# A selective-scan layer with a feed-forward block: both ends of the program rewritten, VectorE taking the first tile's convolution and splits, and the last three tiles' feed-forward part given buffers of its own

## The diff under test

At the start, tile 0's convolution, its sums and the splits of its rows are computed by VectorE instead of GpSimd. VectorE's set-up is reordered: the selectors and the constants of the feed-forward part are built later, between the first tile's steps. Tile 0's rows are stored and read back in two groups with semaphores of their own. The loads of the A rows and of the late weights move behind later input tiles, and for the first tiles ScalarE's instructions stand at other places in the iteration, with one table set for silu and sine loaded by hand. TensorE spreads the first step's row earlier.

At the end, the loops stop at the last tile and a closing part in each engine takes the rest. The last three tiles get separate buffers for the sine term (in parts of `dA`, which the scan has left), separate PSUM banks for their products, and work in halves of 512 columns; VectorE takes the rounding of the turns, half of the scaling and adding, and the last normalisations; GpSimd has the other half. The last output tile is stored by two queues.

```diff
+            def first_rows():
+
+                for i in range(2):
+                    sp_.wait_ge((s_sl, s_sx)[i], SPLITS)
+                    for q in range(3):
+                        sp_.dma_start(row_store[0, q, i].rearrange("b s i -> s b i"),
+                                      parts[:, i, q, :]).then_inc(m_first_parts[i], 16)
+                for i in range(2):
+                    sp_.wait_ge(m_first_parts[i], 16 * 3)
+                    for q in range(3):
+                        row = 32 * q + N + B * i
+                        sp_.dma_start(rw[row:row + B, 0, :, :], row_store[0, q, i]).then_inc(m_first_rows[i], 16)
 
...
-                    if 2 <= j.tile(8) < 4:
+                    if 4 <= j.tile(8) < 6:
                         load_a_rows(j.slot(8, 2))
-                    if j.tile(8) == 4:
+                    if j.tile(8) == 5:
                         load_more_weights()
...
                             pe.wait_ge(s_set["dve"], CONSTANTS)
                             T.matmul(Y[:, 0:2 * N], bc[0:N, :], lb[0:N, 0:2 * N], start=True, stop=True).then_inc(s_set["pe"], 1)
-                    if t < TS - 1 and j.on(0):
+                    if t == 14 and j.tile(0) == LAST:
+                        first_down(j, (0, 1, 2))
+                    if t < TS - 1 and j.on(0) and j.tile(0) + t > 0:
                         spread_x(j, 0, t + 1)
                     if t == TS - 1 and j.on(1):
-                        spread_x(j, 1, 0)
+                        spread_x(j, 1, 0 if j.tile(1) > 0 else 1)
...
+                    if t == 10 and j.tile(1) == 0:
+                        spread_x(j, 1, 0)
...
+            def closing():
+                a, b, c = LAST - 2, LAST - 1, LAST
+
+                def down(outp, k, blocks):
+                    for m in blocks:
+                        last = T.matmul(outp, t_kf[k][:, m, :], wf2[:, m, :], start=(m == 0), stop=(m == MF - 1))
+                    if blocks[-1] == MF - 1:
+                        last.then_inc(t_w2[k], 1)
+
+                c_products(Tiles(None, c), 0, 3)
+                ffn_down(Tiles(None, c), -3, (4,))
+                pe.wait_ge(s_v, TILES)
+                pe.wait_ge(s_r1, b + 1)
+                for m in range(MI):
+                    last = T.transpose(G2[:, P * m:P * (m + 1)], v[:, P * m:P * (m + 1)], ident)
+                last.then_inc(s_vT, 1)
+                ffn_down(Tiles(None, c), -3, (5,))
+                pe.wait_ge(s_vTe, TILES)
+                out_proj(Tiles(None, c), 0, (0, 1, 2, 3))
+                ffn_down(Tiles(None, c), -3, (6, 7))
+                pe.wait_ge(s_x1, b + 1)
+                pe.wait_ge(s_xkTe, TILES)
+                for k in range(MH):
+                    last = T.transpose(G0[:, P * k:P * (k + 1)], x1[:, P * k:P * (k + 1)], ident)
+                last.then_inc(s_x1T, 1)
+                pe.wait_ge(t_act[a], 1)
+                pe.wait_ge(s_ah, 2 * TS * TILES)
+                down(X[0][:, 0:H], a, (0, 1))
+                pe.wait_ge(s_x1Te, b + 1)
+                pe.wait_ge(s_p1, PAIRS * TILES)
+                up(E[:, 0:I], wf1, 0, 0, 4, x1T).then_inc(t_hm[b], 1)
+                pe.wait_ge(t_x1, 1)
+                pe.wait_ge(s_r1, TILES)
+                for k in range(MH):
+                    last = T.transpose(G2[:, P * k:P * (k + 1)], x1[:, P * k:P * (k + 1)], ident)
+                last.then_inc(s_x1T, 1)
+                up(E[:, I:2 * I], wf1, 0, 4, 8, x1T).then_inc(t_hm[b], 1)
+                pe.wait_ge(s_x1Te, TILES)
+                pe.wait_ge(s_r2, LAST - 2)
+                up(G1[:, :], wf1, 0, 0, 4, xT).then_inc(t_hm[c], 1)
+                up(G0[:, :], wf1, 0, 4, 8, xT).then_inc(t_hm[c], 1)
+                down(X[0][:, 0:H], a, (2, 3))
+                pe.wait_ge(t_act[a], 2)
+                down(X[0][:, 0:H], a, (4, 5, 6, 7))
+                pe.wait_ge(t_act[b], 1)
+                down(Y[:, 0:H], b, (0, 1, 2, 3))
+                pe.wait_ge(t_act[b], 2)
+                down(Y[:, 0:H], b, (4, 5, 6, 7))
+                pe.wait_ge(t_act[c], 1)
+                down(G2[:, 0:H], c, (0, 1, 2, 3))
+                pe.wait_ge(t_act[c], 2)
+                down(G2[:, 0:H], c, (4, 5, 6, 7))
+
+            iterations(body, TILES)
+            closing()
...
-                    act.wait_ge(s_cc, j.count(k + 3, CONVS))
-                    act.wait_ge(s_cbm, j.count(k - 1))
                     if j.tile(k + 3) == 0:
+                        tables(SILU_SIN_SET)
                         act.wait_ge(s_set["dve"], CONSTANTS)
                         S.activation(tt[:, 3, :], tt[:, 1, :], ACT.Sin, scale=SIN_SCALE).then_inc(s_set["act"], 1)
                         S.activation(tt[:, 4, :], tt[:, 2, :], ACT.Sin, scale=SIN_SCALE).then_inc(s_set["act"], 1)
+                    act.wait_ge(s_cc, j.count(k + 3, CONVS))
+                    act.wait_ge(s_cbm, j.count(k - 1))
...
-                    if t == 6:
+                    if t == (9 if j.tile(2) == 0 else 6):
                         silus_and_sine(j, 0)
...
-                    if t == 12 and j.on(1):
+                    if t == (9 if j.tile(1) == 0 else 12) and j.on(1):
...
-                    if t == 15:
+                    if t == (13 if j.tile(3) == 0 else 8 if j.tile(1) == 0 else 15) and j.tile(0) < LAST:
                         rstds(j, 0)
-                    if t == 15 and j.on(1):
+                    if t == (11 if j.tile(1) == 0 else 15) and j.on(1):
                         decays(j, 1, 2)
...
+            def closing():
+                a, b, c = LAST - 2, LAST - 1, LAST
+
+                def sine(k, h):
+                    S.activation(t_kf[k][:, HALVES[h], :], t_kr[k][:, HALVES[h], :], ACT.Sin,
+                                 scale=SIN_SCALE).then_inc(t_sin[k], 1)
+
+                def relu(k, h):
+                    act.wait_ge((t_qv, t_qp)[h == BY_POOL[k]][k], 2)
+                    half = t_kf[k][:, HALVES[h], :]
+                    S.activation(half, half, ACT.Relu).then_inc(t_act[k], 1)
+
...
+                act.wait_ge(s_f, a + 1)
+                act.wait_ge(s_ah, 2 * (TS * LAST + 6))
+                sine(a, 0)
+                sine(a, 1)
+                exp_ln_tables()
...
+                roots(0)
+                act.wait_ge(s_vT, TILES)
+                S.copy(flat(vg[:, :, :]), G2[:, :]).then_inc(s_vTe, 1)
+                relu(a, 0)
+                relu(a, 1)
+                act.wait_ge(s_x1T, b + 1)
+                act.wait_ge(s_hm, 2 * (a + 1))
+                S.copy(flat(x1T[:, :, :]), G0[:, 0:H]).then_inc(s_x1Te, 1)
+                act.wait_ge(t_b1, 1)
+                act.wait_ge(s_x1, b + 1)
+                act.wait_ge(s_ln2, LAST - 3)
+                act.wait_ge(s_shift, ROUNDS)
+                roots(1)
+                tables(SILU_SIN_SET)
+                act.wait_ge(s_x1T, TILES)
+                act.wait_ge(s_hs, TILES)
+                S.copy(flat(xT[:, :, :]), G2[:, 0:H]).then_inc(s_x1Te, 1)
+                act.wait_ge(t_f[b], 2)
+                act.wait_ge(s_ah, 2 * TS * TILES)
+                sine(b, 0)
+                act.wait_ge(t_f[b], 4)
+                sine(b, 1)
+                second_hidden(c)
+                act.wait_ge(t_f[c], 2)
+                sine(c, 0)
+                relu(b, 0)
+                relu(b, 1)
+                act.wait_ge(t_f[c], 4)
+                sine(c, 1)
+                exp_ln_tables()
+                relu(c, 0)
+                act.wait_ge(t_b2, 2)
+                act.wait_ge(t_x1, 1)
+                act.wait_ge(s_shift, ROUNDS + 1)
+                roots(2)
+                relu(c, 1)
...
+                for g in range(2, 4):
+                    S.dma_start(out_t[bass.ds(c, 1), :, g, :, :].rearrange("n h b c -> (n h) b c"),
+                                ot[32 * g:32 * (g + 1), c % 2, :]).then_inc(m_out[c % 2], 16)
+
+            iterations(body, TILES)
+            closing()
...
+            dve.wait_ge(s_set["pool"], 1)
+            dve.wait_ge(s_hse, 2)
...
+            for k in range(K):
+                w, c = prow("conv_w")[:, k::K], prow("conv_b")
+                for m in range(MI):
+                    dst, src = by_strip(cv[:, k, m, :]), by_step(hs[:, m, B * k:B * k + P])
+                    if k == 0:
+                        last = V.tensor_scalar(dst, src, w[:, m:m + 1], c[:, m:m + 1], MUL, ADD)
+                    else:
+                        last = V.tensor_scalar(dst, src, w[:, m:m + 1], None, MUL)
+            last.then_inc(s_cc, 1)
+            dve.wait_ge(s_cc, 1)
+            V.tensor_tensor(flat(cv[:, 2, :, :]), flat(cv[:, 2, :, :]), flat(cv[:, 3, :, :]), ADD).then_inc(s_cc, 1)
+            V.tensor_tensor(flat(cv[:, 0, :, :]), flat(cv[:, 0, :, :]), flat(cv[:, 1, :, :]), ADD).then_inc(s_cc, 1)
+            dve.wait_ge(s_cc, 3)
+            V.tensor_tensor(flat(cu[:, :, :]), flat(cv[:, 0, :, :]), flat(cv[:, 2, :, :]), ADD).then_inc(s_cc, 1)
...
+                    if j.tile(2) == 0:
```

(169 more changed lines are left out.)

145 lines of the change are left out of this document (128 added, 17 removed).

## The program it belongs to

```python
proj = hidden_states @ in_proj_w.T
hs, gate = proj[..., :I], proj[..., I:]
x = conv(hs, conv_w) + conv_b              # 4 taps along the sequence
u = silu(x)
x_dbl = u @ x_proj_w.T
dt, Bm, Cm = rmsnorm(x_dbl[..., :R]), rmsnorm(x_dbl[..., R:R + N]), rmsnorm(x_dbl[..., R + N:])
dt = softplus(dt @ dt_proj_w.T + dt_proj_b)
dA = exp(dt[..., None] * -exp(A_log))
dBu = (dt * u)[..., None] * Bm[:, :, None, :]
h_t = dA_t * h_(t-1) + dBu_t               # 1024 steps in sequence
y = (einsum('lbin,bln->bli', h_seq, Cm) + u * D) * silu(gate)
x = layernorm(hidden_states + y @ out_proj_w.T)
hidden = x @ W1 + b1
q = hidden + (cos(theta) * w_real + sin(theta) * w_imag) * w_imag * sin(theta + hidden * 0.1) * 0.1
out = layernorm(x + relu(q) @ W2 + b2)
```

## Baseline

| | us |
|---|---|
| median of 3 runs | 1989.81 |
| lowest and highest | 1987.98, 1992.59 |
| the profiled execution | 1994.87 |
| its span | 1993.1 |
| PE busy | 1912.0 (96%) |
| DVE busy | 1818.4 (91%) |
| ACT busy | 1808.3 (91%) |
| POOL busy | 1765.5 (89%) |

### Profiler output for the unedited kernel

The page is one execution under the profiler, slowest core; times in us unless marked ns, Lnnn a source line. Parts: engine busy times, 40 slices in busy tenths (PEclk is TensorE's granted clock), DMA queues, the critical chain, the costliest instruction groups (busy, mean ns, idle before and its releaser), DMA issues.

```text
span 1993.1 us, 40109 instructions
## 1 busy us (share of the span) xinstructions
PE 1912.0 (96%) x11398; PEld 1236.4 (62%) x11398; DVE 1818.4 (91%) x4158; ACT 1808.3 (91%) x2754; POOL 1765.5 (89%) x2566
## 2 busy tenths in 40 slices
PE   4789999999999999999999999999999999999994
PEld 4445666666666666666666666666666666666553
DVE  3699999999999999999999999999999999999981
ACT  3788999999999999999999999999999999999973
POOL 5758999999999999999999999999999999998555
PEclk7799999999999999999999999999999999999997
DMA  6433243234234333423433432343243234333300
GB/s 140 82 67 64 49 80 73 62 67 79 63 60 80 68 61 73 73 64 64 80 67 60 75 73 64 64 80 67 57 77 73 64 65 79 64 56 72 73 8 11
DMA packets 92571, 134.48 MB, mean 67 GB/s; under 512 B 12669, under 2 KB 88189, under 8 KB 89022
## 3 DMA queue, kind: packets, MB, share of 16 engines
q1 hardware_dynamic: 92350, 131.92, 34.5%
HBM read 71.57 MB, written 58.72 MB: 65 GB/s over the span
## 4 chain that ended last, share of the span: by engine, by line
PE 87%; DVE 5%; issue 3%; ACT 2%; POOL 1%; DVEq 0%; ACTq 0%; POOLq 0%
PE G L375 16%; PE Y L367 12%; PE G L383 11%; PE X L358 11%; PE E L351 10%; PE G L389 5%; PE G L466 3%; PE G L491 3%; PE G L403 3%; PE Y L414 3%; PE Y L496 3%; PE G L475 2%; DVE X L816 2%; DVE ah L811 2%; PE G L408 1%
## 5 line engine op out<-in xcount | busy, mean ns | idle before, releaser
L816 DVE SCALAR_TENSOR_TENSOR X<-X,bs,ah 128x256 f32<-128x256 f32 (+1 forms) x1408 | 815.6, 603 | 27.3 <-PE X L358 7.3
L811 DVE TENSOR_TENSOR ah<-X,dA 128x256 f32<-128x256 f32 (+1 forms) x1408 | 721.9, 534 | 58.9 <-PE Y L367 25.8
L562 ACT ACTIVATE dA<-E 128x1024 f32<-128x1024 f32 x512 | 524.4, 1024 | 78.7 <-PE E L351 77.6
L568 ACT ACTIVATE dA<-dA 128x1024 f32<-128x1024 f32 x512 | 543.1, 1061 | 0.7
L358 PE MATMUL X<-rw,selX 96*128 96x512 bf16 x1024 | 393.0, 384 | 13.6 <-DVE ah L811 12.8
L351 PE MATMUL E<-rw,selE 96*128 96x512 bf16 x1024 | 307.1, 381 | 5.5 <-ACT dA L562 2.9
L375 PEld LDWEIGHTS G<-x1T,wf 128*128 128x128 f32 x2048 | 262.9, 191 | 51.3 <-issue 29.9
L383 PE MATMUL G<-wf,kf 128*128 128x256 f32 x1024 | 275.2, 393 | 16.4 <-ACT kf L693 16.4
L1044 POOL TENSOR_SCALAR cv<-hs,prm 128x128 f32<-128x128 f32 x768 | 277.5, 384 | 0.0
L367 PE MATMUL Y<-ah,cz 128*32 128x512 f32 x2048 | 274.3, 608 | 0.0
L375 PE MATMUL G<-x1T,wf 128*128 128x128 f32 x2048 | 269.8, 275 | 2.3 <-DVE r L838 1.2
(11 more groups left out here) (151 smaller groups left out, 3316.0 us busy)
## 6 DMA issues: line engine op xcount, KB each, us to landing
row_store<-parts SPq DMA_DIRECT2D x384, 128.0 KB, 2.4
rw<-row_store SPq DMA_DIRECT2D x192, 256.0 KB, 6.4
xn<-in_x SPq DMA_DIRECT2D x256, 32.0 KB
xk<-in_x SPq DMA_DIRECT2D x256, 32.0 KB
out<-ot SPq DMA_DIRECT2D x256, 32.0 KB
wf<-in_w SPq DMA_DIRECT2D x2, 1024.0 KB, 7.5
rw<-a_parts SPq DMA_DIRECT2D x6, 256.0 KB, 7.4
win<-in_w_in SPq DMA_DIRECT2D x2, 512.0 KB, 4.7
```

The costliest lines, as they stand in the source:

```text
L562: S.activation(pair(j, k, t), E[:, :], ACT.Exp).then_inc(s_p1, 1)
L568: S.activation(pair(j, k, t), pair(j, k, t), ACT.Exp, scale=-1.0).then_inc(s_da, 1)
L811: V.tensor_tensor(ah[:, t % ASTEPS, c], X[(t - 1) % 2][:, c], dA[:, step_slot(j, 0, t), c], MUL).then_inc(s_ah, n)
L816: V.scalar_tensor_tensor(X[t % 2][:, c], X[t % 2][:, c], bs[:, j.slot(0, RING), t:t + 1], ah[:, t % ASTEPS, c], MUL, ADD).then_inc(s_h, n)
```

## On the chip

New time over old: 0.9891, so faster.

| | before | after |
|---|---|---|
| median, us | 1989.8 | 1969.5 |
| lowest and highest, us | 1987.98, 1992.59 | 1965.71, 1970.83 |
| the profiled execution, us | 1994.87 | 1965.71 |
| its span, us | 1993.1 | 1963.9 |

The ratio of after to before is 0.9891, with a 95% interval from 0.9877 to 0.9905: about 1.1% faster, or 20 us. The forecast was 1948 us, 42 less than before.

The account below looks back on a forecast made before the run. The prediction took the kernel as bound between its ends by the scan with TensorE, about 29 us a tile for 64 tiles, unchanged. Start 17 us plus end 25 gave 42 us less: 1948 us, range 1937 to 1962.

Parts of the forecast that it names:

- the start's 17: Stretch until the first scan instruction, 70.81 us before: earlier u, normalisation, splits and a shorter DRAM way together save 17 us.
- The convolution on VectorE: Start: sixteen VectorE multiplies cost at most 5.0 us, so tile 0's u is ready near 23 instead of 29.22, 6 us less.
- The normalisation and the splits on VectorE: Start: tile 0's normalisation no longer stands behind other copies, about 2 us less; splits on VectorE end some 6 us sooner.
- The way through DRAM "which stays": Start: from splits to first scan instruction 17.75 us, mostly through DRAM, which stays; halved reads and earlier decays take 3 off.
- "Halved reads": Start, tile 0's rows read back from DRAM: halved reads, together with earlier decays, take 3 us off.
- the earlier decay on ScalarE: Start, before the first scan instruction: earlier decays, together with halved reads, take 3 us off.
- The other way to lose that was named: Next tiles' rows, still convolved by GpSimd, hold up the scan and the closing part delays its last steps: about 1995 us; slower 0.01.
- The end: After the scan's last product: last tile's chain some 26 us, output near 1960 instead of 1988; 28 less, counted 25 for VectorE's queue.

## Afterwards

### Why the prediction was wrong: the start was worth nothing, the end most of what was counted

**Main cause.** 42 us were forecast, 17 from the start and 25 from the end; about 20 were measured, 1969.5 us instead of 1989.8. The kernel before with the new closing part alone took 1969.0 us, 19.2 less than the kernel before beside it, so the end gave the gain and most of the missing 22 us are the start's 17. These failed because tile 0's rows were computed 12.8 us earlier, but reached TensorE 2.3 us later than before: its first product with them, the first of the scan's exponents, started at 67.83 us instead of 65.55. SyncE issued late weights ahead of the stores of these rows, so that the reads went out 12.8 us after the last split instead of 3.8, and the rows were read back in halves, which took 14.8 us instead of 8.7 up to that product.

**The convolution on VectorE: right.** It was to bring u, the silu of tile 0's convolution, 6 us sooner, since four 128x128 multiplies took 1.25 us; sixteen took 3.47 us and u was ready at 23.46 for 29.22, 5.8 us sooner.

**The normalisation and the splits on VectorE: right, nearly.** Another 2 and 6 us were counted for them (the splits cut tile 0's rows into bf16 parts); u, norm and splits together were 12.8 us sooner (40.28 for 53.06), where 14 were forecast.

**The way through DRAM "which stays", 3 us shorter: the step that failed.** Tile 0's split rows are stored to DRAM and read back spread over the partitions. This way was taken over from the kernel before, less 3 us. From the end of the splits to the first scan instruction, 17.75 us were measured before, about 15 forecast, and 30.8 came. By parts:

| from the last split's end, us | before | after |
|---|---|---|
| to the issue of the first read | 3.79 | 12.79 |
| from there to the exponents' first product | 8.70 | 14.76 |
| from there to the first scan instruction | 5.26 | 3.25 |

The first row of the table is SyncE's order and the DMA engines' load. The change moved the A rows (the rows of A, spread over the partitions for the same product) and 3.2 MB of late weights behind later input tiles, straight ahead of the stores of tile 0's rows. SyncE was still issuing them when the parts were complete and began the stores 4.9 us after; the stores then went out in 3.9 us and landed behind the weights, which kept the DMA engines 0.99 busy at 394 GB/s from 45 to 50 us: a store took 5.6 us (median) from issue to landing instead of 2.4, and the reads were issued 4.05 us after the last store had been, where it had been 1.8. With whole reads in both, requesting the weights after the rows brought the reads out at 46.85 instead of 54.84.

The second row of the table is the form of the reads. "Halved reads" had been counted as a saving; they cost about 6 us. Six transfers of 8 partitions took 14.8 us from issue to first use, and 15.3 with the A rows and the late weights loaded at their old places, ahead of them; three transfers of 16 partitions with the same bytes took 8.9. The changed kernel with whole reads in place of the halved ones took 1964.5 us. These times are measured; why the halved form is slower is argued. A reason that fits stands in the Trainium skill, "DMA: Bandwidth & Descriptors", section "Why a DMA increments its semaphore by 16 and not by 1": a transfer is spread over the largest number of engines up to 16 that divides the slowest dimension of both its sides. By that a transfer of 8 rows uses 8 of them. The trace doesn't list the engines, but with the loads at their old places the mean busy share of the 16, from the first read's issue to the first product, was 0.49 with halved reads (50.5 to 65.7 us) and 0.74 from the issue to the last landing with whole ones (51.6 to 60.2 us), which agrees. That six transfers were issued instead of three may have had a part in it and wasn't tried by itself.

The third row of the table is what the earlier decay on ScalarE was meant to give, and it gave 2.0 us.

The other way to lose that was named, the next tiles' rows or the closing part holding up the scan, did not come: after the first, the next two tiles took 27.58 and 28.87 us (before 29.34 and 28.87), and from its first scan instruction to its last the last tile took 25.49 in both.

**What a repaired start is worth.** Even the full 17 us weren't reached by any order of work that was tried; the earliest first scan instruction came at 61.99 us, 8.8 ahead of the kernel before. With whole reads and the late weights after the rows, the first product started at 58.24 without waiting for a transfer: TensorE arrives there only after stages of the next two tiles, a limit that the forecast didn't look for (before, it would have been free 2.48 us ahead of that product). And VectorE then waited 9.02 us for the same weights, because their scaling stands in its order ahead of the scan: 1971.2 us, nothing gained. With the scaling in the first tile of the scan the first scan instruction came at 61.99, 9.1 us ahead of the change's 71.08, but the first tile took 34.9 us instead of 30.5: 2.5 for the two scalings, 1.3 in the stretch of low clock behind them. The fifth tile started 4.6 us earlier, and the time was 1963.1, about 6 us less than the change's by the medians.

**The end: right in mechanism, less in size.** 25 us were counted. In the traces the stretch from the scan's last product to the end of the span fell from 58.8 to 35.1 us, 23.7 less, in the change and 23.6 less with the closing part alone; by the medians the closing part alone gave 19.2. A part is the clock and not the new order by itself. The last two tiles' down projections took 6.16 and 6.77 us before, at granted clocks of 0.60 and 0.54 after TensorE had idled 4.21 and 9.68 us, and 3.62 and 3.72 us at 1.00 in after, 5.6 us less for the same products.

From the scan's last product the last tile's output was to start after 26 us and started after 30.4. The last down projection ended at 1954.67, but VectorE took up its sum only at 1956.84, having waited 1.96 us for a store to free the output buffer of the tile before, and the last output itself waited 0.35 us for another store:

```profile
1956.52 0.41 DVE L1226 TENSOR_SCALAR ot<-r,rstd,shift 128x256 f32<-128x256 f32 x1 [1.96 <-DMA out<-ot]
1956.84 0.42 DVE L1215 TENSOR_TENSOR r<-G,x1b 128x256 f32<-128x256 f32 x1
```

By the chain that ended last, VectorE's queue handed over the two outputs before these only at 1952.68, SyncE then needed about 0.62 us for each of their stores, and the store that the last output waited for landed at 1959.07. A second term is GpSimd's scaling for the last tile: four 128x128 blocks took 3.07 us, where half of the 3.47 for eight would be 1.7. VectorE also rounded the last tile's second half 1.85 us late (ready at 1945.09, taken up at 1946.94), but that cost nothing visible: the down projection started on the first half at 1950.95 and ran on without a gap.

**What stays open.** By the traces 29.2 us lie between the two profiled executions and by the medians 20.3. The end gives 23.7 of the first figure. Of the 5.5 us inside the scan, 4.3 are there after the first four tiles: 2.7 are the fourth tile, which took 31.6 us instead of 28.87 where the granted clock of before fell to 0.58, and 1.8 the second, 27.58 instead of 29.34. Tiles of 31.6 to 31.7 us came up in two of the other profiled starts too, once in the third, once in the fourth tile, so in three of the eight traces of all the kernels here. What brings such a fall wasn't settled. Why the medians show 3.4 us less than the end alone gives wasn't either; it is of the size of the 5 us by which the profiled execution of before lies above its median, and no faster execution of before was profiled.

### What to carry to other kernels

When a stage is moved ahead, follow its result through every queue up to the instruction that uses it: a load that was free at its old place becomes the critical wait when it stands ahead of the newly urgent transfers, on the issuing queue, on the DMA engines and in the program of the engine that waits for it. Cutting a read by partitions to start half of it sooner can cost more than it gains, here 6 us from 16 to 8 partitions; look at the time from issue to first use. An end in which single tiles pass through waiting engines could be costed from the durations of the kernel before to within a few us, but these durations hold the clock that TensorE had been granted between its waits, and the output stores need a place in the sum. A start needs the second-longest path beside the longest.

### What the runs showed of the hardware

- Reads of 128 KB from DRAM into 8 partitions, six of them, took 14.8 and 15.3 us from first issue to first use; three of 256 KB into 16 partitions took 8.7 and 8.9.
- While the A rows were in flight in after, between 35 and 40 us, the DMA engines were 0.85 busy at only 97 GB/s; with the late weights, from 45 to 50 us, 0.99 busy at 394 GB/s. The five issues of the late weights took SyncE 8.2 us in after (34.09 to 42.26) and 2.9 in before (33.34 to 36.27).
- From the fifth tile on, most tiles of the scan took 29.09 us at a granted clock of 1.00. The fourth took 28.87 at 1.00 and 31.6 where it fell to 0.58 and 0.74 for some 10 us, so one fall of the clock in the start cost 2.7 us, as much as one of the smaller terms that were summed.
- Sixteen products of 128x256 took 3.72 us at a granted clock of 1.00 and 6.77 at 0.54.
- Stores of 128 KB from SBUF to DRAM took 2.4 us (median) from issue to landing with few loads in flight, and 5.6 with the late weights ahead of them.
